# Graph attention on one core: edges in chunks of 128 and nodes in groups of 128 in place of 125, and another order of the front

## The chip, the cores and the metric

The kernel runs on one core of one Trainium2 chip, with its five engines (TensorE or PE, VectorE or DVE, ScalarE or ACT, GpSimd or POOL, SyncE or SP) and 16 DMA engines. The metric is the device time of one execution in microseconds (us). The kernel before took 1191.2 us, the median of three runs (1190.28 to 1200.01).

## What is computed

One layer of graph attention with a layer norm ahead of it, for 6250 nodes of 256 features and 106250 edges (src, dst, 64 edge features), with the edges sorted by dst:

```python
h = jnp.maximum(_layernorm(x, axis=-1), 0.0)
# inside _L0_gnn_ref:
z = h @ W.T
a_src, a_dst, a_e = (A[0, :F_OUT], A[0, F_OUT:2 * F_OUT], A[0, 2 * F_OUT:])
logits = z[src] @ a_src + z[dst] @ a_dst + e_feat @ a_e
e = jax.nn.leaky_relu(logits, ALPHA)
m = jax.ops.segment_max(e, dst, num_segments=N)
ex = jnp.exp(e - m[dst])
alpha = ex / jax.ops.segment_sum(ex, dst, num_segments=N)[dst]
h_out = jax.ops.segment_sum(alpha[:, None] * z[src], dst, num_segments=N)
return x + h_out
```

The kernel never gathers z. It uses s = h·(Wᵀa_src) and d = h·(Wᵀa_dst) per node, sums alpha-weighted rows of h, and multiplies the sum of a node by Wᵀ at the end.

## The kernel before, in words

**The front** normalizes all nodes. x lies in SBUF as 125 partitions of 50 rows ("columns" of nodes below), and five steps take ten columns each. In a step VectorE makes statistics and a chain of small operations (`normal`, lines 464 to 521), ScalarE a square root in the middle of that chain (`root`) and then ten ReLUs into `hs` (`relu`). s and d of six columns come from TensorE: three pairs are turned (`turn`), copied to SBUF by ScalarE (`move`) and multiplied by two vectors (`dots`); s of the other four comes from one VectorE operation each, with a running sum (`dot`, line 433), and their d later (line 1072). Then SP stores the ten columns, as rows of 258 numbers (h, a 1, s), to `node_table` in DRAM (line 255). `hs` lies in slots 1 to 3 of the tile `gathered_rows`, so the gathers may use only slot 0 until the late d are made.

Meanwhile GpSimd makes constants and identities, converts lists of edges' ends (`listed`, line 279; loaded on ScalarE's queue, line 370, behind the weights) and lines of dst (lines 282 to 286), from which a flag is made that says whether edges are sorted and every chunk lies near its group of nodes. With the flag at 0 `sorted_path` runs.

**The sorted path** goes through blocks of G = 17 chunks of 125 edges. For each block GpSimd issues 17 indirect DMAs (line 778), each of which brings 128 rows of `node_table` to 128 partitions; `index` is 128 partitions wide and its last three rows are zeros from a memset (line 782). Four slots hold four blocks; a slot is given back by `slot_free` when the window's first sums are done. VectorE adds the landed s to the edges' term (line 1020), TensorE turns the result into lines (837), VectorE scans for each node's maximum over 64 places both ways (1029, 1031), TensorE turns that back (878), ScalarE takes the exponential (935). VectorE then makes 29 matrices of weights per window of 125 nodes (`wts`, line 997: where a column number equals the edge's node, the exponential, otherwise 0), and TensorE multiplies each with 257 columns of the gathered rows into `acc` (line 820). The window's result is divided (928), turned (845), multiplied by Wᵀ (853), added to x (1057) and stored (753). ScalarE also makes 0/1 rows of dst for the d of the edges (913, 918).

Chunk c lies at place c + 1 of the blocks, so 850 chunks need 51 blocks: the last has one chunk and no gathers. Every engine runs its own instruction list in the order written here; waits are on semaphores. A loop of four blocks is unrolled by hand in `steps`.

## Time and profile before

| | us |
|---|---|
| median of three runs | 1191.2 |
| profiled execution | 1191.78 |
| its span | 1190.0 |
| GpSimd busy | 825.9 (69%) |
| TensorE busy | 970.6 (82%) |
| VectorE busy | 745.0 (63%) |
| ScalarE busy | 473.0 (40%) |
| first gather issued | 83.85 |
| last gather issued | 1157.16 |

The span runs from the first to the last instruction. Busy time does not contain instructions of an engine's sequencer, such as waits and the issue of DMAs; a gather on GpSimd counts as busy while its descriptors are made, not while its rows travel. Mean granted clock of TensorE is 0.877 of full speed.

### The profile page before, as it was taken

To read this page: it belongs to the slowest core of one execution; us is meant where nothing else is said; L and a number is where in the kernel's file an instruction comes from. 1 tells how busy PE (TensorE), PEld (TensorE's weight loads), DVE (VectorE), ACT (ScalarE), POOL (GpSimd) and SP (SyncE) were. 2 spreads that over 40 slices of the span, in tenths; PEclk is the share of its full clock that TensorE was granted. 3 is DMA by queue.
4 is the path that set the end of the run, shared out by engine and by line. 5 is a ranking of instruction groups with operands and counts; after the bars stand their busy time and mean duration, and the time that the engine had idled before them with its cause. 6 is when DMAs were issued, how large, how long until landed. Compare 5 with 4: busy or idle time off the path is not lost.

```text
span 1190.0 us, 17774 instructions
## 1 busy us (share of the span) xinstructions
PE 970.6 (82%) x5054; PEld 790.3 (66%) x5054; DVE 745.0 (63%) x2668; ACT 473.0 (40%) x597; POOL 825.9 (69%) x871
## 2 busy tenths in 40 slices
PE   2854779978889888898878898988798879898996
PEld 1743567766777676676767676766676767676774
DVE  2854457667566575665756666667476566575764
ACT  2647324334343253432534434434343343343530
POOL 1217777777777777777777777777777777777760
PEclk9555798998989898998998898989898989889899
DMA  9457665766756657666676575665665756657550
GB/s 236 143 176 185 162 176 153 181 167 150 197 152 169 177 154 172 173 166 171 160 186 161 153 191 151 171 177 154 169 173 152 194 152 169 178 153 193 150 138 18
DMA packets 177759, 196.39 MB, mean 165 GB/s; under 512 B 128235, under 2 KB 141999, under 8 KB 177102
## 3 DMA queue, kind: packets, MB, share of 16 engines
q0 software_dynamic: 40800, 112.34, 35.8%
q1 hardware_dynamic: 134264, 82.65, 27.3%
q10 hardware_dynamic: 2672, 1.15, 0.5%
q8 instruction: 9, 0.15, 0.1%
q14 instruction: 14, 0.11, 0.0%
HBM read 182.96 MB, written 13.53 MB: 165 GB/s over the span
## 4 chain that ended last, share of the span: by engine, by line
POOL 66%; issue 22%; PE 3%; DVE 1%; POOLq 0%; DMA 0%; ACT 0%; DVEq 0%
POOL gathered_rows L778 66%; PE acc L820 3%; DMA gathered_rows<-node_table,index 0%; DVE wts L997 0%; PE z_ps L853 0%; POOLq L776 0%; POOLq L702 0%; PE turn_bank L837 0%; POOLq L60 0%; PE aggT_ps L845 0%; POOLq L713 0%; ACT ex L935 0%; PE turn_bank L878 0%; DVE leaky L1042 0%; DVE below L1045 0%
## 5 line engine op out<-in xcount | busy, mean ns | idle before, releaser
L778 POOL DMA_INDIRECT gathered_rows<-node_table,index x850 | 814.6, 958 | 259.8 <-issue 258.7
L820 PE MATMUL acc<-gathered_rows,wts 125*125 125x257 f32 x2876 | 754.8, 420 | 75.9 <-DVE wts L997 62.4
L820 PEld LDWEIGHTS acc<-gathered_rows,wts 125*125 125x125 f32 x2876 | 585.3, 209 | 199.9 <-DVE wts L997 75.0
L997 DVE TENSOR_SCALAR wts<-iota,rel,ex 125x125 f32<-125x125 f32 x1438 | 372.9, 365 | 14.6 <-ACT ex L935 14.6
L913 ACT ACTIVATE apart<-dst_bc,id_now 125x2125 bf16<-125x2125 int16 x153 | 188.2, 1293 | 8.5 <-DMA dst_wide<-dst_pad 7.8
L918 ACT ACTIVATE is_dst<-apart,one_col 125x2125 bf16<-125x2125 bf16 x153 | 188.3, 1294 | 6.9 <-PE d_ps L806 5.0
L935 ACT ACTIVATE ex<-below 125x17 f32<-125x17 f32 x51 | 11.1, 218 | 400.6 <-DVE below L1045 380.2
L1020 DVE TENSOR_TENSOR r<-gathered_rows,ee 125x17 f32<-125x17 f32 x50 | 9.1, 183 | 217.0 <-DMA gathered_rows<-node_table,index 216.9
L928 ACT ACTIVATE agg<-acc,den 125x256 f32<-125x256 f32 x50 | 23.7, 473 | 185.4 <-DVE den L1007 185.4
L806 PE MATMUL d_ps<-d_now,is_dst 125*125 125x3 bf16 x1452 | 95.3, 200 | 1.5 <-DVE d_now L962 1.5
L806 PEld LDWEIGHTS d_ps<-d_now,is_dst 125*125 125x125 bf16 x1452 | 90.9, 142 | 3.1 <-DVE d_now L962 1.7
L837 PE MATMUL turn_bank<-ident,r 125*17 125x125 f32 x153 | 28.5, 301 | 69.1 <-DVE r L1020 56.8
L837 PEld LDWEIGHTS turn_bank<-ident,r 125*17 125x17 f32 x153 | 13.3, 102 | 84.8 <-DVE r L1020 62.2
L1029 DVE TENSOR_TENSOR_SCAN fwd<-cut,turn_bank 17x188 f32<-17x188 f32 x51 | 27.2, 534 | 57.9 <-PE turn_bank L837 57.9
L977 DVE TENSOR_TENSOR ef_a<-ef,ae_ps 125x1088 f32<-125x1088 f32 x50 | 63.4, 1268 | 0.0
L983 DVE TENSOR_REDUCE ee<-ef_a 125x17 f32<-125x1088 f32 x50 | 63.3, 1266 | 0.0
L1039 DVE TENSOR_TENSOR both<-turn_bank,d_dst 125x17 f32<-125x17 f32 x51 | 9.0, 176 | 81.7 <-PE turn_bank L878 81.7
L853 PE MATMUL z_ps<-WT,aggT 128*125 128x256 f32 x200 | 52.0, 382 | 0.5 <-ACT aggT L931 0.5
L931 ACT COPY aggT<-aggT_ps 128x250 f32<-128x250 f32 x50 | 18.4, 368 | 66.0 <-PE aggT_ps L845 66.0
L853 PEld LDWEIGHTS z_ps<-WT,aggT 128*125 128x125 f32 x200 | 37.5, 188 | 6.6 <-ACT aggT L931 0.7
L379 ACT ACTIVATE gathered_rows<-x_all,shift,rstd 125x256 f32<-125x256 f32 x50 | 27.3, 596 | 5.4 <-DVE shift L519 5.4
L845 PE MATMUL aggT_ps<-ident,agg 125*128 125x125 f32 x100 | 19.8, 280 | 10.7 <-ACT agg L928 10.7
(111 smaller groups left out, 422.2 us busy)
## 6 DMA issues: line engine op xcount, KB each, us to landing
dst_bc<-dst_pad SPq DMA_DIRECT2D x51, 531.2 KB
ef<-in_edge_attr SPq DMA_DIRECT2D x50, 476.0 KB
gathered_rows<-node_table,index POOLq DMA_INDIRECT x850
node_table<-gathered_rows SPq DMA_DIRECT2D x5, 1128.8 KB
x_all<-in_x SPq DMA_DIRECT2D x10, 560.0 KB
x_now<-in_x SPq DMA_DIRECT2D x50, 112.0 KB
out<-o SPq DMA_DIRECT2D x50, 112.0 KB
ef<-in_edge_attr SPq DMA_DIRECT2D x50, 55.2 KB
```

The costliest lines, as they stand in the source:

```text
L379: nc.scalar.activation(hs[:, NT * k.c + j, 0:F], x_all[:, bass.ds(k.times(NT, j), 1), :] .rearrange("p a f -> p (a f)"), ACT.Relu, bias=sh ...
L778: pool.indirect_dma_start(out=rows[:, s, j, :], **on_row(table, index[:, s, j:j + 1])).then_inc(gathered[s], 16)
L806: mm = nc.tensor.matmul(d_ps[:, h, 3 * b:3 * b + 3], one_hot, d3_now[:, h, w, :], start=(n == 0), stop=(n == len(hot) - 1))
L820: mm = nc.tensor.matmul(acc[:, w.c % 2, 0:F + 1], wts[:, n, :], rows[0:CH, chunk // G % UNROLL, chunk % G, 0:F + 1], start=(n == first), s ...
L837: mm = nc.tensor.transpose(three_ps[:, CH * n:CH * n + CH], r[:, h, n:n + G], ident[0:CH, 0:CH])
L853: mm = nc.tensor.matmul(z_ps[:], aggT[:, c, :], WT[:, c, :], start=(c == 0), stop=(c == KF - 1))
L913: nc.scalar.activation(apart[:, to], dst_bc[0:WN, h, of], ACT.Abs, scale=-1.0, bias=id_now[:, h, w:w + 1]).then_inc(apart_made, 1)
L918: nc.scalar.activation(is_dst[:, to], apart[:, to], ACT.Relu, scale=-1.0, bias=one_col[:]).then_inc(is_dst_made, 1)
L977: nc.vector.tensor_tensor(ef_a[:], ef[:, h], ae_ps[:].unsqueeze(1).broadcast_to([CH, G, FE]), ALU.mult).then_inc(ef_a_made, 1)
L983: nc.vector.tensor_reduce(ee[:, h, :], ef_a[:], AX.X, ALU.add).then_inc(ee_made, 1)
L997: ins = nc.vector.tensor_scalar(wts[:, n, :], iota[:, at:at + WN], rel[:, h, b:b + 1], ex[:, h, b:b + 1], ALU.is_equal, ALU.mult)
L1029: nc.vector.tensor_tensor_scan(fwd[:, 1:HALO + CH], cut[:, h, 0:HALO + CH - 1], wide_ps[:, 1:HALO + CH], -BIG, ALU.add, ALU.max)
```

## The change

Edges go in chunks of 128 and nodes in windows of 128: 831 chunks (the last with 10 edges) in 49 windows (the last with 106 nodes) and 49 blocks. All 128 indices of a gather are real, so the memset of `index` goes; the last block gathers 15 chunks. A place c + 1 for the last chunk now lies in the last block that gathers. The split of SP's DMAs into 112 and 13 partitions goes in the sorted path. d travels to DRAM in rows of 125 and back in rows of 128.

The front keeps its 125 partitions of 50 columns (`PN`, `TN`). Of a step's ten columns TensorE now takes four (two pairs), GpSimd makes s of two (`dots` on GpSimd: a product of 512 columns and eight halving sums), VectorE keeps four. d of GpSimd's columns joins the late ones: 30 in place of 20. SP loads two steps of x, waits for the weights, then loads the rest; it stores steps 0 and 1 ahead of its wait for the line of dst16. The ends of the last chunk come in two more small DMAs on ScalarE's queue.

```diff
-    WN = CH = 125
-    NW, NC = N // WN, E // CH
+    PN = 125
+    TN, EP = N // PN, E // PN
+    WN = CH = 128
+    NW, NC = -(-N // WN), -(-E // CH)
+    LAST_N, LAST_E = N - WN * (NW - 1), E - CH * (NC - 1)
-    NP, ON_PE = 3, 6
-    ON_DVE = NT - ON_PE
+    NP, ON_PE, ON_POOL = 2, 4, 2
+    ON_DVE = NT - ON_PE - ON_POOL
-    G = NC // NW
-    NB = NW + 1
+    G = -(-NC // NW)
+    NB = NW
-        late_d = [NT * k + ON_PE + j for k in range(NS) for j in range(ON_DVE)]
+        late_d = [NT * k + j for k in range(NS) for j in range(ON_PE, NT)]
...
+                    load(0)
+                    load(1)
+                    sp.wait_ge(weights_in, 48)
+                    for k in range(2, NS):
                         load(k)
...
+                    store(0)
+                    store(1)
                     sp.wait_ge(pads_out, 16 * 5)
                     sp.wait_ge(line16_made, 1)
                     sp.dma_start(line_of(dst16_pad[CH:CH + E]), line16[:]).then_inc(line16_out, 16)
...
+                    for k in range(2, NS):
+                        store(k)
...
+                    def dots(k):
+
+                        pool.wait_ge(h_made, NT * k + ON_PE + ON_POOL)
+                        if k:
+                            pool.wait_ge(pool_dots, k)
+                        t = NT * k + ON_PE
+                        nc.gpsimd.tensor_tensor(products[:], hs[:, t:t + ON_POOL, 0:F],
+                                                uv_bc[:, 0:1, :].broadcast_to([PN, ON_POOL, F]), ALU.mult).then_inc(pool_product, 1)
+                        for n, half in enumerate((128, 64, 32, 16, 8, 4, 2, 1)):
+                            pool.wait_ge(pool_product, 8 * k + n + 1)
+                            done, into = (pool_dots, hs[:, t:t + ON_POOL, S:S + 1]) if half == 1 else (
+                                pool_product, products[:, :, 0:half])
+                            nc.gpsimd.tensor_tensor(into, products[:, :, 0:half], products[:, :, half:2 * half],
+                                                    ALU.add).then_inc(done, 1)
+
+                    pool.wait_ge(uv_bc_kept, 1)
+                    dots(0)
+                    dots(1)
                     pool.wait_ge(line_in, 48)
...
+                    for k in range(2, NS):
+                        dots(k)
...
                         turn(k, 0)
                         turn(k, 1)
                         dots(k, 0)
-                        turn(k, 2)
                         dots(k, 1)
-                        dots(k, 2)
...
-                        move(k, 2)
                         relu(k, 8)
                         relu(k, 9)
...
-                    if has(k, 0, NW):
-                        for p, n in ((0, FRONT_P), (FRONT_P, CH - FRONT_P)):
-                            sp.dma_start(ef[p:p + n, h], edge_attr[bass.ds(edges, GE), :].rearrange(
-                                "(g p) c -> p g c", p=CH)[p:p + n]).then_inc(loaded[h], 16)
+                    if has(k, 1, NW):
+                        sp.dma_start(ef[:, h], edge_attr[bass.ds(edges, GE), :].rearrange(
+                            "(g p) c -> p g c", p=CH)).then_inc(loaded[h], 16)
...
-                    for j in range(G):
+                    for j in range(G if has(k, 1, NW) else IN_LAST):
                         pool.indirect_dma_start(out=rows[:, s, j, :],
                                                 **on_row(table, index[:, s, j:j + 1])).then_inc(gathered[s], 16)
...
-                    nc.gpsimd.memset(index[:], 0).then_inc(index_cleared, 1)
                     pool.sem_inc(slot_free, 1)
...
-                    last = k.i is None and k.c == NB - 1
-                    if last:
-                        wide(k)
```

Three places show how this moves instructions. GpSimd in the front, after its constants; `listed` holds the edges' ends, `line` dst. Before:

```order
L276 CAST iota<-iota_i 125x375
L279 CAST rows_f<-listed 85x1250 x2
L282 CAST line<-line 125x850
L283 CAST line_f<-line 125x914
L285 TENSOR_TENSOR rise<-line_f 125x850
L286 TENSOR_TENSOR rise<-line_f 125x850
```

Now, up to the second step's product (the same nine follow for it, then the four line operations, then 27 more for steps 2 to 4):

```order
L304 CAST rows_f<-listed 83x1280 x2
L312 TENSOR_TENSOR products<-gathered_rows,uv_bc 125x512
L318 TENSOR_TENSOR products<-products 125x2x128
L318 TENSOR_TENSOR products<-products 125x2x64
L318 TENSOR_TENSOR products<-products 125x2x32
L318 TENSOR_TENSOR products<-products 125x2x16
L318 TENSOR_TENSOR products<-products 125x2x8
L318 TENSOR_TENSOR products<-products 125x2x4
L318 TENSOR_TENSOR products<-products 125x2x2
L318 TENSOR_TENSOR gathered_rows<-products 125x2
L312 TENSOR_TENSOR products<-gathered_rows,uv_bc 125x512
```

The line operations moved behind 18 operations that wait for ReLUs of steps 0 and 1.

ScalarE in one step of the front (`hT` is a turned pair, `nt_std` the root for the next step, the last two rows s and d of TensorE's columns). Before:

```order
L379 ACTIVATE gathered_rows<-x_all,shift,rstd 125x256 x2
L385 COPY hT<-turn_ps 128x500
L379 ACTIVATE gathered_rows<-x_all,shift,rstd 125x256 x2
L373 ACTIVATE nt_std<-nt_var 125x10
L385 COPY hT<-turn_ps 128x500
L379 ACTIVATE gathered_rows<-x_all,shift,rstd 125x256 x4
L403 COPY gathered_rows<-dots_ps 125x6
L404 COPY d_all<-dots_ps 125x6
```

Now:

```order
L426 ACTIVATE gathered_rows<-x_all,shift,rstd 125x256 x2
L432 COPY hT<-turn_ps 128x500
L426 ACTIVATE gathered_rows<-x_all,shift,rstd 125x256 x2
L420 ACTIVATE nt_std<-nt_var 125x10
L426 ACTIVATE gathered_rows<-x_all,shift,rstd 125x256 x4
L449 COPY gathered_rows<-dots_ps 125x4
L450 COPY d_all<-dots_ps 125x4
```

The copy behind the root is gone; the ReLUs follow the root.

TensorE at the end of the sorted path (`turn_bank<-ident,r` turns the logits to lines, `turn_bank<-ident,top` the maxima back, `z_ps` is the product with Wᵀ). Before:

```order
L837 MATMUL turn_bank<-ident,r 17x125 x3
L820 MATMUL acc<-gathered_rows,wts 125x257 x12
L845 MATMUL aggT_ps<-ident,agg 128x125 x2
L820 MATMUL acc<-gathered_rows,wts 125x257 x5
L853 MATMUL z_ps<-WT,aggT 125x256 x2
L820 MATMUL acc<-gathered_rows,wts 125x257 x5
L878 MATMUL turn_bank<-ident,top 125x17
L820 MATMUL acc<-gathered_rows,wts 125x257
L845 MATMUL aggT_ps<-ident,agg 128x125 x2
L853 MATMUL z_ps<-WT,aggT 125x256 x2
```

Now:

```order
L948 MATMUL turn_bank<-ident,top 128x17
L893 MATMUL acc<-gathered_rows,wts 128x257 x19
L918 MATMUL aggT_ps<-ident,agg 128x128 x2
L893 MATMUL acc<-gathered_rows,wts 128x257 x5
L926 MATMUL z_ps<-WT,aggT 128x256 x2
L893 MATMUL acc<-gathered_rows,wts 128x257 x4
L918 MATMUL aggT_ps<-ident,agg 128x128 x2
L926 MATMUL z_ps<-WT,aggT 128x256 x2
```

Behind the last transpose of the maxima there are now all sums of the last window, and ahead of them no further transpose of r.

## Rows read from the trace of the kernel before

**Rows 1.** Page, chain of work that ended last: share of the span by engine.

```profile
POOL 66%; issue 22%; PE 3%; DVE 1%; POOLq 0%; DMA 0%; ACT 0%; DVEq 0%
```

**Rows 2.** Groups: line, engine, operation, out<-in, xcount | busy us, mean ns | idle before.

```profile
L778 POOL DMA_INDIRECT gathered_rows<-node_table,index x850 | 814.6, 958 | 259.8 <-issue 258.7 <-ACT index L896 1.1
...
L1020 DVE TENSOR_TENSOR r<-gathered_rows,ee 125x17 f32<-125x17 f32 x50 | 9.1, 183 | 217.0 <-DMA gathered_rows<-node_table,index 216.9
...
L1072 DVE CUSTOM_DVE_ANT_0 product<-gathered_rows,uv_bc 125x256 f32<-125x256 f32 x20 | 7.0, 417 | 0.0
```

**Rows 3.** Gather stretch: us, then PE, PEld, DVE, ACT, POOL busy, PEclk, DMA.

```profile
84.00:1157.00 1073.00, 901.72 (x4731) 730.11 (x4732) 685.62 (x2435) 431.10 (x500) 814.31 (x850) 0.89 0.65 168
```

**Rows 4.** Timeline, GpSimd, gathers: start, us, line, operation, xcount [idle before <-releaser].

```profile
83.85 1.24 POOL L778 DMA_INDIRECT gathered_rows<-node_table,index  x1 [1.14 <-ACT index L896]
...
88.01 1.07 POOL L778 DMA_INDIRECT gathered_rows<-node_table,index  x1 [0.31 <-issue]
...
610.49 1.04 POOL L778 DMA_INDIRECT gathered_rows<-node_table,index  x1 [0.30 <-issue]
...
1156.21 0.95 POOL L778 DMA_INDIRECT gathered_rows<-node_table,index  x1 [0.31 <-issue]
```

**Rows 5.** Timeline, VectorE, tail.

```profile
1158.93 0.18 DVE L1020 TENSOR_TENSOR r<-gathered_rows,ee 125x17 f32<-125x17 f32 x1 [4.13 <-DMA gathered_rows<-node_table,index]
```

**Rows 6.** Timeline, TensorE, tail.

```profile
1177.35 2.34 PE L820 MATMUL acc<-gathered_rows,wts 125*125 125x257 f32 x10
...
1181.30 0.70 PE L820 MATMUL acc<-gathered_rows,wts 125*125 125x257 f32 x2 [1.41 <-DVE wts L997]
```

**Rows 7.** Timeline, ScalarE (ACTq: its queue's DMA issues), front.

```profile
4.36 17.76 ACTq L370 DMA_DIRECT2D listed<-in_dst  x2
...
27.46 1.09 ACT L379 ACTIVATE gathered_rows<-x_all,shift,rstd 125x256 f32<-125x256 f32 x2 [1.16 <-DVE shift L519]
...
35.77 1.09 ACT L379 ACTIVATE gathered_rows<-x_all,shift,rstd 125x256 f32<-125x256 f32 x2 [1.29 <-DVE shift L519]
...
46.77 1.09 ACT L379 ACTIVATE gathered_rows<-x_all,shift,rstd 125x256 f32<-125x256 f32 x2 [0.99 <-DVE shift L519]
...
57.88 1.09 ACT L379 ACTIVATE gathered_rows<-x_all,shift,rstd 125x256 f32<-125x256 f32 x2 [0.99 <-DVE shift L519]
...
63.08 0.20 ACT L373 ACTIVATE nt_std<-nt_var 125x10 f32<-125x10 f32 x1
...
64.14 1.09 ACT L379 ACTIVATE gathered_rows<-x_all,shift,rstd 125x256 f32<-125x256 f32 x2
66.23 1.09 ACT L379 ACTIVATE gathered_rows<-x_all,shift,rstd 125x256 f32<-125x256 f32 x2 [0.99 <-DVE shift L519]
...
68.98 1.09 ACT L379 ACTIVATE gathered_rows<-x_all,shift,rstd 125x256 f32<-125x256 f32 x2
...
75.18 0.17 ACT L403 COPY gathered_rows<-dots_ps 125x6 f32<-125x6 f32 x1 [1.60 <-PE dots_ps L330]
```

**Rows 8.** Timeline, VectorE, front and first block.

```profile
42.17 1.90 DVE L499 TENSOR_SCALAR nt_var<-nt_sq_all 125x10 f32<-125x10 f32 x1
...
50.70 0.17 DVE L499 TENSOR_SCALAR nt_var<-nt_sq_all 125x10 f32<-125x10 f32 x1
...
108.76 0.18 DVE L1020 TENSOR_TENSOR r<-gathered_rows,ee 125x17 f32<-125x17 f32 x1 [1.24 <-DMA gathered_rows<-node_table,index]
```

**Rows 9.** Timeline, GpSimd, front.

```profile
37.43 1.23 POOL L279 CAST rows_f<-listed 85x1250 f32<-85x1250 int32 x1 [3.66 <-DMA listed<-in_dst]
...
40.51 1.60 POOL L285 TENSOR_TENSOR rise<-line_f 125x850 f32<-125x850 f32 x1
42.07 1.98 POOL L286 TENSOR_TENSOR rise<-line_f 125x850 f32<-125x850 f32 x1
```

**Rows 10.** Timeline, VectorE, weights and `cut` of one window.

```profile
607.49 7.47 DVE L997 TENSOR_SCALAR wts<-iota,rel,ex 125x125 f32<-125x125 f32 x29 [0.28 <-ACT ex L935]
...
616.73 0.27 DVE L980 TENSOR_SCALAR cut<-fall 17x252 f32<-17x252 f32 x1
```

More of the change, by code:

```diff
@@ L370, in _ @@
                             act.dma_start(listed[p:p + n, s], ends[p:p + n]).then_inc(rows_in[s], 16)
+                    act.wait_ge(src_set, 1)
+                    for given, into in ((src, src_all[0:LAST_E, NC - 1:NC]), (dst, last_i[:])):
+                        act.dma_start(into, given[E - LAST_E:E].rearrange("(p a) -> p a", a=1)).then_inc(last_in, 16)
                     def root(k):
@@ L427, in dot @@
                     def dot(k, j):
[L429 removed]
+                        first = ON_PE + ON_POOL
+                        wait(dve, h_made, k.times(NT, first + j + 1))
                         if ON_DVE * k.c + j >= 2:
                             wait(dve, dots_made, k.times(ON_DVE, j - 1))
[L432 removed]
+                        t = NT * k.c + first + j
                         nc.vector.tensor_tensor_reduce(junk[:, j % 2, :], hs[:, t, 0:F], uv_bc[:, 0, :],
@@ L710, in has, with window_rows, loads_to @@
             return k.i is not None or 0 <= k.c + d < n
+        def window_rows(w):
+            if w.i is None and w.c == NW - 1:
+                return ((0, LAST_N // 16 * 16), (LAST_N // 16 * 16, LAST_N % 16))
+            return ((0, WN),)
+        def loads_to(k):
+            if k.i is None and k.c == NW - 1:
+                return 16 * (3 * k.turns(2, 2) + 1)
+            return 16 * 3 * k.turns(2, 2)
         def if_sorted(engine, body):
@@ L795, in targets @@
                     wait(pe, d_kept, k.times(1, -1))
-                    here = [b for b in range(G) if k.i is not None or k.c < 2 or G * k.c - 1 + b < NC]
+                    here = [b for b in range(G) if k.i is not None or G * k.c - 1 + b < NC]
                     for b in here:
@@ L870, in one @@
                         outer(k.plus(-2))
-                    if has(k, 0, NB) and not last:
+                    if has(k, 0, NB):
                         wide(k)
@@ L894, in indices @@
                 def indices(k):
-                    nc.scalar.copy(index[0:CH, k.c % UNROLL, :], src_all[:, bass.ds(k.times(G), G)]).then_inc(index_made, 1)
+                    nc.scalar.copy(index[:, k.c % UNROLL, :], src_all[:, bass.ds(k.times(G), G)]).then_inc(index_made, 1)
                 views = ((slice(0, GE), slice(0, GE), 1),
@@ L904, in one_hots @@
                     h = k.c % 2
-                    n_loads = 4
-                    if has(k, 0, NW):
-                        act.wait_ge(loaded[h], 16 * n_loads * k.turns(2, 2))
-                    else:
-                        act.wait_ge(loaded[h], 16 * (n_loads * k.turns(2) + 2))
+                    act.wait_ge(loaded[h], loads_to(k))
                     wait(act, is_dst_made, k.times(3))
@@ L966, in edge_terms @@
                     h = k.c % 2
-                    n_loads = 4
-                    if has(k, 0, NW):
-                        dve.wait_ge(loaded[h], 16 * n_loads * k.turns(2, 2))
-                    else:
-                        dve.wait_ge(loaded[h], 16 * (n_loads * k.turns(2) + 2))
+                    dve.wait_ge(loaded[h], loads_to(k))
                     wait(dve, fall_made, k.times(2))
@@ L1003, in one @@
                     if has(k, -2, NW):
-                        dve.wait_ge(wts_used, k.times(5, -6))
+                        dve.wait_ge(wts_used, k.times(5, -6 if has(k, -1, NW) else -7))
                         nc.vector.tensor_scalar(den[:, 0:1], acc[:, h, F:F + 1], TINY, None, ALU.max).then_inc(den_made, 1)
@@ L1017, in one @@
                         s = k.c % UNROLL
-                        dve.wait_ge(gathered[s], 16 * G * k.turns(UNROLL, UNROLL))
+                        dve.wait_ge(gathered[s], 16 * G * k.turns(UNROLL, UNROLL) - (0 if has(k, 1, NW) else 16 * (G - IN_LAST)))
                         dve.wait_ge(ee_made, k.times(1, 1))
@@ L1053, in one @@
                     if has(k, -2, NW):
-                        wait(dve, x_now_in[h], 32 * k.turns(2))
+                        wait(dve, x_now_in[h], 16 * k.turns(2) + (0 if has(k, -1, NW) else 16))
                         dve.wait_ge(z_made, k.times(1, -1))
-                        wait(dve, stored[h], 32 * k.turns(2, -2))
+                        wait(dve, stored[h], 16 * k.turns(2, -2))
                         nc.vector.tensor_tensor(o[:, h, :], z_ps[:], x_now[:, h, :], ALU.add).then_inc(o_made, 1)
```

159 lines of the change are left out of this document (93 added, 66 removed).

## The prediction

> **What bounds the kernel now.** Read the chain of waits first [rows 1]: GpSimd's own work is 66% of it and "issue", time in which the engine waited for nothing that the profile shows, another 22%. The groups by line name the work [rows 2]: 850 indirect gathers, 814.6 us busy at 958 ns, with 258.7 us of "issue" between them. Then the stretch table [rows 3]: between 84 and 1157 us GpSimd's busy time is the gathers' 814.3 us and nothing else, while TensorE is busy 901.7 of 1073 us, VectorE 685.6 and ScalarE 431.1. TensorE's figure is larger, but it waits for VectorE's weights, and VectorE waits for gathers (216.9 us at line 1020 [rows 2]); GpSimd waits for nobody. GpSimd's timeline shows the beat [rows 4]: one gather of 0.95 us, longer in places, then 0.30 us, from 83.85 us to 1157.16 us without a break; the last starts at 1156.21 and ends 0.95 later; (1157.16 - 83.85 + 0.30) / 850 = 1.263 us a gather. So the program has three parts that add up: a front of 83.85 us, 850 x 1.263 us of gathers, and a tail of 32.8 us after the last gather is issued. What the gather stretch's other engines do is covered as long as GpSimd stays the slowest.
>
> The profiled execution took 1191.78 us with a span of 1190.0, so 1.8 us lie around the span; it is 0.6 us over the median of 1191.2. The sum is made against 1191.78.
>
> **Gathers.** A gather moves 128 rows before and after: the tile and the index were already 128 partitions wide, with three filler indices, and the order shows 128x258 in both kernels. Only their number falls, from 850 to ceil(106250 / 128) = 831, the last group having 15. 19 x 1.263 = **-24.0 us**; with the shortest beat, 1.25 us [rows 4], it is -23.8, so the bounds are close. The number of gathers in a full group stays 17, and with it the 21.5 us that the other engines have for a window. Their work per window grows by 128/125 at most (ScalarE's 0/1 rows, VectorE's weights), 2.4% of at most 901.7/1073 of the stretch: still covered by GpSimd. If the cover went, TensorE would be the next bound, and it would need 18% more work for that.
>
> **Tail.** Before, chunk 849 falls into a 51st block that has no gathers; VectorE and TensorE pass through its whole chain once more at the end (TensorE's order shows one more transpose of r and of top, and one more matmul into acc). After, the block of the last gathers is the last. From the row that adds the landed s column (1158.93 [rows 5]) to the end are 31.1 us. What remains: up to the end of the second-last group of sums, 1177.35 + 2.34 = 1179.69 [rows 6], 20.8 us, less one of 22 matmul pairs (0.23 us); then what followed the final sums, 1190.0 - 1182.00 [rows 6], 8.0 us. That is 28.5, so **-2.6 us**; bounds 0 (the sums are no earlier) and -4.
>
> **Front.** Four terms, each an estimate from rows.
> The start: ScalarE is held in its own DMA issue until 4.36 + 17.76 = 22.1 us, and its first ReLU is at 27.46 [rows 7]. Weights on an emptier queue land sooner, but ScalarE's stall is with the index rows behind them, and those keep their number (1,700 to 1,660 rows of 500 or 512 bytes) and their place; two small DMAs come behind, and wait for the same room. SP now waits for the weights before it loads x's third to fifth step, which VectorE needs only later. I take -0.8 us; bounds +2 (two more issues) and -8 (most of the stall goes).
> The steps: ScalarE's step drops the third of its copies, which stands between the root's end, 63.08 + 0.20 = 63.28, and the next ReLU at 64.14: 0.86 us [rows 7], four times 3.4. Against it GpSimd now runs nine tensor operations per step, 1,022 columns. Two of 850 columns took 1.60 and 1.98 us [rows 9], so 1.9 to 2.4 us and nine fixed costs, together about 4 us (2.8 to 6.6). While those ran, VectorE's small operations stretched, one of 0.17 to 1.90 us [rows 8]. Half of the 3.4 is given back: -1.7, bounds -3.4 and +3.
> Step 1 took 46.77 - 35.77 = 11.0 us against 66.23 - 57.88 = 8.35 [rows 7]; that is the stretching by the line casts and differences. They now follow two rounds of dots, and so fall into step 2, where TensorE turns the index rows and VectorE waits anyway. I take -2; bounds -4 and +1.
> The last store: now it leaves at ScalarE's copy, 75.18 us, after 1.60 us of waiting for TensorE's third pair [rows 7], which is gone; next late is GpSimd's round of dots. It starts at the sixth ReLU, 68.98 + 1.09 = 70.1 [rows 7], and with 4 us ends at 74.1: -1.1, bounds -2.3 and +1.5.
> Sum **-5.6 us**. The memset of the index tile goes, for which ScalarE's first index copy waited and through that the first gather (1.14 us behind the copy [rows 4]): **-0.3**, bounds 0 and -1.
>
> **What is covered.** VectorE makes 30 late dots in place of 20: 10 x 7.0 / 20 = 3.5 us (line 1072, [rows 2]), before the first block. There it had 1.24 us to spare (its row at 108.76 in [rows 8]), so the first block comes 2.2 us later; the first slot is wanted back four groups, 86 us, after the first gather, and VectorE waits 4.3 us a window (216.9 / 50), so it costs nothing. SP's split DMAs of 112 and 13 partitions become one of 128: SP is no bound. In the front SP's waits for stores 0 and 1 now stand ahead of dst16's; that transfer is wanted only at the end of the front.
>
> **The sum**: 1191.8 - 24.0 - 2.6 - 5.6 - 0.3 = **1159.3 us**, taken as 1159. First gather at about 78, last one issued at about 1127.
>
> **Rivals.**
> 1. *The weights instruction lames the gathers* (slower side). At 125 columns a weights instruction takes 7.47 / 29 = 0.258 us; `cut`, with 252 columns, took 0.27 [rows 10], twice the columns in the same time. If an even 128 lets the weights run as `cut` does, two columns a tick, VectorE could keep GpSimd from writing its row descriptors. Gathers beside the weights now take up to 1.04 in place of 0.95 [rows 4], and 1.07 beside unbroken two-input dots (88.01). About 6 gathers a window lie there: at 1.07 each, 6 x 49 x 0.10 = +29 us, 1188; at the worst seen, 1.24 (the first gather [rows 4]), 6 x 49 x 0.27 = +79, 1238. It decides from 0.039 us on the mean gather (32.5 / 831). Against it: the weights disturb the gathers already at 125 columns, as they would if they ran in that way now and needed their fixed time for two scalars per partition. 6%, two thirds of it slower than before. The Trainium skill (VectorE: DVE Perf Modes, Mode 2×_2P) lets an odd size take that mode where source and target agree, as 125 and 125 do; by that rule the mode does not change and the gathers stay as they are. Its SBUF page (SBUF — State Buffer, Who interferes with whom) says that such an instruction shuts GpSimd out for its whole length; no row here shows so hard a block.
> 2. *GpSimd's dots set the front.* At 6.6 us a round, from 38.7 (end of the index cast [rows 9]): two rounds, 5.5 us of line work, three rounds, 77.2 us against 75.2, and at 8 us, 84.2. The front then loses 2 to 9 us: 1167 to 1174. For it: nine dependent operations, whose fixed cost no row shows. 12%.
> 3. *ScalarE's stall goes too*: the first ReLU at 19 to 20 in place of 27, but the index rows still land near 37 and TensorE wants them in step 2, so some 12 us in all: 1153. 8%.
> 4. *A gather's time follows its real rows*: the three fillers cost nothing now, and a gather of 128 takes 128/125. Then 831 x 1.293 = 1074.6 us against 1073.6, no gain there, and 1184. Against it: GpSimd's time is for descriptors, and those are 128 in both. 2%.
>
> **How the numbers follow.** My forecast has 72%. The range 1150 to 1172 takes in the front's bounds that lie together around it, case 3 and the nearer half of case 2, and leaves out the rest of 2, and 1 and 4. A difference under 1% (11.9 us) can't be told from none. Faster by more: the forecast, 2 and 3, 92%. Within 1%: 4 and a third of 1, 4%. Slower: the rest of 1, 4%.
>
> **What the profile after would show.** Right: 831 gathers, at 1.25 to 1.27 us a beat with no releaser but "issue"; the first near 78 us; 30 us or less from the last one's end to the span's end; one transpose of r fewer after it. Wrong: a mean gather of over 0.97 us and weights under 0.22 us (rival 1); SP's last stores released by GpSimd's last sum, later than 75 us (2); ScalarE's first ReLU before 22 us (3); gathers of 0.98 us everywhere, also where VectorE is idle (4). The forecast fails if the first gather is later than 84 us, since then the front's four terms are wrong together.

## The result, and the profile after

The changed kernel took 1157.0 us, the median of four runs (1156.73 to 1157.71), beside 1192.24 for the kernel before, run four times beside it: ratio 0.9697, 95% interval 0.9667 to 0.9726, 35.2 us less. Its profiled execution took 1157.06 us with a span of 1155.3; the span before was 1190.0. The 34.7 us between the two spans come from these places:

| part | before, us | after, us | change | forecast |
|---|---|---|---|---|
| front, to the first gather | 83.85 | 72.30 | -11.55 | -5.9 |
| gathers, first to end of last | 1073.3 | 1051.5 | -21.9 | -24.0 |
| tail, end of last gather to end | 32.84 | 31.55 | -1.3 | -2.6 |

The time was forecast to 2 us, the parts less well: the front gave 5.6 us more, the other two 3.4 us less. That the sum came so near is in part luck.

The page of the changed kernel: gathers, TensorE's sums, the weights, VectorE's wait for the gathers; then the chain of waits by engine.

```profile
L852 POOL DMA_INDIRECT gathered_rows<-node_table,index x831 | 798.5, 961 | 261.3 <-issue 252.9
L893 PE MATMUL acc<-gathered_rows,wts 128*128 128x257 f32 x2814 | 752.6, 426 | 120.8 <-DVE wts L1058 108.0
L1058 DVE TENSOR_SCALAR wts<-iota,rel,ex 128x128 f32<-128x128 f32 x1407 | 367.6, 364 | 14.0 <-ACT ex L1001 13.4
L1081 DVE TENSOR_TENSOR r<-gathered_rows,ee 128x17 f32<-128x17 f32 x49 | 9.0, 183 | 240.5 <-DMA gathered_rows<-node_table,index 240.5
...
POOL 66%; issue 22%; PE 4%; DVE 1%; DMA 0%; POOLq 0%; ACT 0%; ACTq 0%; DVEq 0%
```

Beside [rows 1, 2], the chain is as it was: gathers and the time between them. All but the first wait for "issue" alone (the other 8.4 us are the first one's wait for ScalarE), and VectorE waits for them longer than before.

GpSimd's timeline after: its last round of sums, the first gathers, one beside no late dot, one near the end.

```profile
59.29 1.18 POOL L312 TENSOR_TENSOR products<-gathered_rows,uv_bc 125x512 f32<-125x512 f32 x1 [3.24 <-ACT gathered_rows L426]
60.55 3.09 POOL L318 TENSOR_TENSOR products<-products 125x256 f32<-125x256 f32 x7
63.72 0.20 POOL L318 TENSOR_TENSOR gathered_rows<-products 125x2 f32<-125x2 f32 x1
72.30 1.24 POOL L852 DMA_INDIRECT gathered_rows<-node_table,index  x1 [8.39 <-ACT index L966]
...
79.50 1.07 POOL L852 DMA_INDIRECT gathered_rows<-node_table,index  x1 [0.30 <-issue]
...
83.65 0.95 POOL L852 DMA_INDIRECT gathered_rows<-node_table,index  x1 [0.30 <-issue]
...
1122.81 0.95 POOL L852 DMA_INDIRECT gathered_rows<-node_table,index  x1 [0.30 <-issue]
```

(1123.76 - 72.30 + 0.30) / 831 = 1.266 us a gather, against 1.263 [rows 4]. The second takes 1.20 us and the third to eighth 1.07 or 1.08, while VectorE makes its 30 late dots (72.08 to 82.52 us).

ScalarE's timeline after: its DMA issue, and the first ReLU pair of each step.

```profile
3.82 6.45 ACTq L413 DMA_DIRECT2D listed<-in_dst  x2
...
17.60 1.09 ACT L426 ACTIVATE gathered_rows<-x_all,shift,rstd 125x256 f32<-125x256 f32 x2 [2.22 <-DVE shift L573]
...
25.13 1.09 ACT L426 ACTIVATE gathered_rows<-x_all,shift,rstd 125x256 f32<-125x256 f32 x2 [0.99 <-DVE shift L573]
...
34.67 1.09 ACT L426 ACTIVATE gathered_rows<-x_all,shift,rstd 125x256 f32<-125x256 f32 x2 [3.16 <-DVE shift L573]
...
47.34 1.09 ACT L426 ACTIVATE gathered_rows<-x_all,shift,rstd 125x256 f32<-125x256 f32 x2 [6.29 <-DVE shift L573]
...
55.37 1.09 ACT L426 ACTIVATE gathered_rows<-x_all,shift,rstd 125x256 f32<-125x256 f32 x2 [1.65 <-DVE shift L573]
...
61.90 0.17 ACT L449 COPY gathered_rows<-dots_ps 125x4 f32<-125x4 f32 x1 [0.25 <-PE dots_ps L375]
```

Against [rows 7], the long issue shrank from 17.76 to 6.45 us and the first ReLU came 9.9 us earlier. The five steps took 7.5, 9.5, 12.7, 8.0 and 6.5 us, in all 44.3 where it had been 47.7 (8.3, 11.0, 11.1, 8.4, 8.9). Step 2 grew. From the copy of s to the first gather it is 10.4 us, before 8.7: the store waits for GpSimd's last sum, which ends at 63.92, 1.85 us behind the copy's end.

### The profile page after: what moved, and what is told of

Same layout as the page of the kernel before. It is cut to its first block, busy times and chain, and to the rows that moved or that the text cites. A ratio compares the mean times of both kernels' runs of the same rounds, so it can differ in the third digit from the quotient of the medians.

```text
span 1155.3 us, 16836 instructions
## 1 busy us (share of the span) xinstructions
PE 898.5 (78%) x4885; PEld 726.4 (63%) x4885; DVE 740.9 (64%) x2628; ACT 461.1 (40%) x575; POOL 830.1 (72%) x897
## 3 DMA queue, kind: packets, MB, share of 16 engines
q0 software_dynamic: 39888, 109.82, 33.9%
## 4 chain that ended last, share of the span: by engine, by line
POOL 66%; issue 22%; PE 4%; DVE 1%; DMA 0%; POOLq 0%; ACT 0%; ACTq 0%; DVEq 0%
POOL gathered_rows L852 66%; PE acc L893 3%; DVE wts L1058 1%; DMA gathered_rows<-node_table,index 0%; PE z_ps L926 0%; POOLq L850 0%; PE turn_bank L910 0%; PE aggT_ps L918 0%; DVE ef_a L1038 0%; POOLq L60 0%; ACT agg L994 0%; POOLq L759 0%; ACT ex L1001 0%; ACTq L782 0%; DVE o L1118 0%
## 5 line engine op out<-in xcount | busy, mean ns | idle before, releaser
L893 PE MATMUL acc<-gathered_rows,wts 128*128 128x257 f32 x2814 | 752.6, 426 | 120.8 <-DVE wts L1058 108.0
L893 PEld LDWEIGHTS acc<-gathered_rows,wts 128*128 128x128 f32 x2814 | 588.5, 215 | 239.7 <-DVE wts L1058 115.0
L1058 DVE TENSOR_SCALAR wts<-iota,rel,ex 128x128 f32<-128x128 f32 x1407 | 367.6, 364 | 14.0 <-ACT ex L1001 13.4
L979 ACT ACTIVATE apart<-dst_bc,id_now 128x2176 bf16<-128x2176 int16 x147 | 184.1, 1315 | 8.0 <-DMA dst_wide<-dst_pad 7.5
L984 ACT ACTIVATE is_dst<-apart,one_col 128x2176 bf16<-128x2176 bf16 x147 | 184.2, 1316 | 2.5 <-PE d_ps L879 0.5
L1038 DVE TENSOR_TENSOR ef_a<-ef,ae_ps 128x1088 f32<-128x1088 f32 x49 | 62.1, 1268 | 0.0
L1044 DVE TENSOR_REDUCE ee<-ef_a 128x17 f32<-128x1088 f32 x49 | 62.0, 1265 | 0.0
L926 PE MATMUL z_ps<-WT,aggT 128*128 128x256 f32 x196 | 50.4, 380 | 0.5 <-ACT aggT L997 0.5
L1090 DVE TENSOR_TENSOR_SCAN fwd<-cut,turn_bank 17x191 f32<-17x191 f32 x49 | 26.4, 539 | 35.8 <-PE turn_bank L910 35.8
L879 PE MATMUL d_ps<-d_now,is_dst 128*128 128x3 bf16 x1419 | 43.3, 165 | 1.8 <-DVE d_now L1027 1.8
L879 PEld LDWEIGHTS d_ps<-d_now,is_dst 128*128 128x128 bf16 x1419 | 39.0, 96 | 3.3 <-DVE d_now L1027 1.9
L426 ACT ACTIVATE gathered_rows<-x_all,shift,rstd 125x256 f32<-125x256 f32 x50 | 27.2, 595 | 14.3 <-DVE shift L573 14.3
```

The costliest lines, as they stand in the source:

```text
L426: nc.scalar.activation(hs[:, NT * k.c + j, 0:F], x_all[:, bass.ds(k.times(NT, j), 1), :] .rearrange("p a f -> p (a f)"), ACT.Relu, bias=sh ...
L879: mm = nc.tensor.matmul(d_ps[:, h, 3 * b:3 * b + 3], one_hot, d3_now[:, h, w, :], start=(n == 0), stop=(n == len(hot) - 1))
L893: mm = nc.tensor.matmul(acc[:, w.c % 2, 0:F + 1], wts[:, n, :], rows[0:CH, chunk // G % UNROLL, chunk % G, 0:F + 1], start=(n == first), s ...
L926: mm = nc.tensor.matmul(z_ps[:], aggT[:, c, :], WT[:, c, :], start=(c == 0), stop=(c == KF - 1))
L979: nc.scalar.activation(apart[:, to], dst_bc[0:WN, h, of], ACT.Abs, scale=-1.0, bias=id_now[:, h, w:w + 1]).then_inc(apart_made, 1)
L984: nc.scalar.activation(is_dst[:, to], apart[:, to], ACT.Relu, scale=-1.0, bias=one_col[:]).then_inc(is_dst_made, 1)
```

## The experiments

Median, first ReLU and first gather of the kernels that ran more than once (two with smaller gathers, one run each, stand further below). The ratio is to the kernel before on the same chip; ReLU and gather are of one profiled execution, and two such executions of the changed kernel differ by 2.1 us in the first gather (72.30 and 70.18).

| kernel | median us | ratio, 95% interval | first ReLU | first gather |
|---|---|---|---|---|
| changed kernel, again | 1158.38 | 0.9702, 0.9668 to 0.9735 | 17.53 | 70.18 |
| changed, SP does not wait | 1167.42 | 0.977, 0.9738 to 0.9802 | 27.63 | 80.72 |
| before, SP waits | 1185.59 | 0.9917, 0.9889 to 0.9944 | 19.54 | 74.12 |
| before, broadcast to 128 | 1188.98 | 0.9959, 0.9943 to 0.9974 | 22.39 | 77.94 |
| chunks alone | 1165.03 | 0.9758, 0.9728 to 0.9788 | 27.88 | 81.93 |
| changed, line work early | 1154.65 | 0.9679, 0.965 to 0.9708 | 17.58 | 70.43 |
| changed, no GpSimd sums | 1152.54 | 0.9657, 0.9639 to 0.9674 | 17.65 | 64.40 |
| that, three copies | 1155.64 | 0.9683, 0.9652 to 0.9713 | 17.34 | 69.32 |
| before, gathers of 125 rows | 1410.41 | 1.1821, 1.1797 to 1.1845 | 27.30 | 83.80 |
| before, 128 columns for d | 1193.52 | 0.9999, 0.9988 to 1.001 | 28.54 | 85.09 |

### Why ScalarE started 9.9 us earlier

```diff
                     load(1)
-                    sp.wait_ge(weights_in, 48)
                     for k in range(2, NS):
```

> The changed kernel without SP's wait for the weights: all twenty loads of x are issued in a row again. What it tells apart is why ScalarE's queue issued its list rows by 11.2 us after the change and by 22.1 us before, and why the first ReLU therefore starts at 17.6 us and not at 27.5. Theory A (the wait keeps x out of the way of ScalarE's small rows): ScalarE's issue again ends at 20 us or later, the first ReLU starts at 25 to 28 us, the first gather 5 to 10 us later than 72.3, time 1162 to 1167 us. Theory B (the vector broadcast to 128 partitions in place of 125 runs over all 16 DMA engines and lands sooner): first ReLU stays at 17 to 19 us, time 1156 to 1158.

The kernel before with that wait added:

```diff
-                    for k in range(NS):
+                    load(0)
+                    load(1)
+                    sp.wait_ge(weights_in, 48)
+                    for k in range(2, NS):
                         load(k)
```

> The kernel before, with one change: SP loads two steps of x, waits for the weights, then loads the rest. Theory A (the wait): ScalarE's issue ends near 11 us, first ReLU at 17 to 19 us in place of 27.5, and the time falls by 5 to 10 us, to 1182 to 1187. Theory B (the broadcast's 128 partitions): no change, first ReLU at 26 to 28 us, 1190 to 1193.

The kernel before with the other broadcast:

```diff
-        ae_bc = sb("ae_bc", [WN, FE], F32)
+        ae_bc = sb("ae_bc", [128, FE], F32)
...
-... .partition_broadcast(WN)).then_inc(weights_in, 16)
+... .partition_broadcast(128)).then_inc(weights_in, 16)
```

> The kernel before, with one change: the vector of the edge features is broadcast to 128 partitions in place of 125. Theory A (SP's wait): nothing moves, first ReLU at 26 to 28 us, 1190 to 1193. Theory B (the 128 partitions): first ReLU at 17 to 20 us, time 1182 to 1187.

ScalarE in the changed kernel without the wait:

```profile
4.31 13.92 ACTq L412 DMA_DIRECT2D listed<-in_dst  x2
18.27 1.95 ACTq L415 DMA_DIRECT2D src_all<-in_src  x1
20.24 2.06 ACTq L415 DMA_DIRECT2D last_i<-in_dst  x1
...
27.63 1.09 ACT L425 ACTIVATE gathered_rows<-x_all,shift,rstd 125x256 f32<-125x256 f32 x2 [1.16 <-DVE shift L572]
```

In the kernel before with the wait (the table load is ScalarE's first work of its own, released by the weights' last piece, the broadcast):

```profile
4.33 6.66 ACTq L373 DMA_DIRECT2D listed<-in_dst  x2
...
14.30 1.28 ACT L412 ACT_TABLE_LOAD   x1 [14.30 <-DMA ae_bc<-in_A]
...
19.54 1.09 ACT L382 ACTIVATE gathered_rows<-x_all,shift,rstd 125x256 f32<-125x256 f32 x2 [1.16 <-DVE shift L522]
```

In the kernel before with the broadcast to 128 partitions:

```profile
3.88 13.17 ACTq L370 DMA_DIRECT2D listed<-in_dst  x2
...
22.39 1.09 ACT L379 ACTIVATE gathered_rows<-x_all,shift,rstd 125x256 f32<-125x256 f32 x2 [1.16 <-DVE shift L519]
```

TensorE's first products, released by the same landing, in the kernel before with its own broadcast and with that to 128 partitions:

```profile
15.20 1.84 PE L296 MATMUL small_ps<-a_col,w_sb 128*128 128x2 f32 x8 [15.20 <-DMA ae_bc<-in_A]
...
9.91 1.84 PE L296 MATMUL small_ps<-a_col,w_sb 128*128 128x2 f32 x8 [9.91 <-DMA ae_bc<-in_A]
```

Both theories hold a part. The wait ends ScalarE's issue at 11 us whatever the broadcast (6.45 and 6.66 us in place of 13 to 18), which brings the first ReLU 7.9 us forward by itself; then the weights are late, at 14.3 us. The broadcast to 128 lands them near 10 us and by itself brings 5.1 us (the issue is 4.6 us shorter). In the changed kernel without the wait those 5.1 us are gone again, since two more small DMAs stand behind in the stalled queue, 1.95 and 2.06 us, and the issue ahead of them takes 0.75 us more. The changed kernel has both and starts at 17.6; the kernel before with both was not run.

The Trainium skill (DMA: Bandwidth & Descriptors, Why a DMA increments its semaphore by 16 and not by 1) says that a transfer is split over the largest number of engines up to 16 that divides its slowest dimension; by that rule 5 for 125 partitions and 16 for 128. The earlier landing agrees; no row here shows the engines.

While x flows, ScalarE's queue (q10) moves about one packet for each of SP's (q1). Packets, MB and share of the DMA engines from 12 to 16 us in the kernel before:

```profile
q1 hardware_dynamic: 215, 0.94, 93.7%
q10 hardware_dynamic: 214, 0.10, 12.0%
```

The same stretch in the changed kernel, where SP, after its pause, is only taking up its loads again:

```profile
q10 hardware_dynamic: 1104, 0.55, 67.8%
q1 hardware_dynamic: 131, 0.52, 47.9%
```

So the list of src is cast at 15.82 us in place of 32.54, and that of dst at 29.60 in place of 37.43 [rows 9]. This is not yet why the issue ends sooner: from 8 to 12 us q10 moved 241 packets in the kernel before and 240 in that with the wait, and yet the issue was over at 22 us in the one and at 11 in the other. What held the issue itself stays open.

### What the rest of the front is worth

The chunks with the old front (three pairs, no GpSimd sums, all of x in a row, the old order of stores):

```diff
-    NP, ON_PE, ON_POOL = 2, 4, 2
+    NP, ON_PE, ON_POOL = 3, 6, 0
...
-                    load(0)
-                    load(1)
-                    sp.wait_ge(weights_in, 48)
-                    for k in range(2, NS):
+                    for k in range(NS):
                         load(k)
```

> Chunks and windows of 128 with the old front: TensorE makes s of six columns and VectorE of four, GpSimd none, SP loads all of x in a row and stores in the old order; the vector of the edge features goes to 128 partitions. My theory (19 gathers fewer and a short tail are -22 and -1.3 us, and the front is worth the rest): 1192 - 23 = 1167 to 1169 us, gathers at a beat of 1.265 us from a first one at 82 to 85 us. Rival (the front is worth little, its 11.5 us would have been had from the chunks, for instance by their 128 partitions): first gather at 72 to 76 us, time 1157 to 1161.

The median is 28.4 us under before's: 2 us better than I expected, though the first gather is at 81.93. Between its profile and that of the kernel before lie -1.9 us in the front, -22.2 in the gathers and -3.0 in the tail; I had put the tail at -1.3. The new front without its wait has its first gather at 80.72, so pairs, GpSimd's sums and store order together bring 1.2 us there. That is less than two executions differ by, and in the whole time they bring nothing that can be told from none (ratio 0.977 with them, 0.9758 without). The wait is worth the other 8.4 (10.5 by the second execution of the changed kernel).

GpSimd's line work moved ahead of the sums of step 1:

```diff
+                    cast(0)
                     pool.wait_ge(uv_bc_kept, 1)
                     dots(0)
-                    dots(1)
+                    cast(1)
                     pool.wait_ge(line_in, 48)
...
+                    dots(1)
                     for k in range(2, NS):
```

> The changed kernel with GpSimd's front work in another order: the cast of src, the sums of step 0, the cast of dst, the line of dst (two casts, two differences, 5.7 us), then the sums of steps 1 to 4; so the line work runs at about 30 to 36 us and no longer at 40.4 to 46.1 us, behind which VectorE's chain of step 2 stretched. My theory (that chain stretches only because GpSimd's two-input operations run beside it): step 2 falls from 12.7 to 8.5 to 10 us, step 1 grows by at most 1 us since the sums of step 0 now lie beside its chain, the last sum of GpSimd ends earlier, first gather at 69 to 71 us, time 1153.5 to 1156. Rival (step 2 is long for another reason, such as the turns of the lists on TensorE that stand in it): step 2 stays at 12 to 13 us, first gather 72 to 73 us, time 1156 to 1158.

Step 2 fell from 12.7 to 8.3 us, a little more than expected, but step 0 went from 7.5 to 8.8 and step 1 from 9.5 to 10.8: 1.9 us are left at the first gather, and by the intervals no certain gain. The stretch went with GpSimd's work to the steps that now lie beside it. The changed kernel's repeat says the same: there step 2 took 7.9 us and step 3 9.8, with the first gather at 70.18, so that 2 us in this place are within what executions differ by.

GpSimd's sums left to VectorE:

```diff
-    NP, ON_PE, ON_POOL = 2, 4, 2
+    NP, ON_PE, ON_POOL = 2, 4, 0
```

> The changed kernel without GpSimd's sums: VectorE makes s of six columns a step, TensorE of four, GpSimd of none. What I hold (the five rounds cost the stretch that they bring to VectorE, and the last store's wait of 1.2 us): VectorE has ten operations of 0.43 us more, part of them while it waits for the root; first gather at 70 to 73 us, time 1154 to 1157.5, so no loss. Rival (GpSimd's help is what shortens the front): each step is longer by up to 0.9 us, first gather 75 to 77 us, time 1159 to 1162.

GpSimd's timeline in it, the line work and the first gather:

```profile
35.30 1.60 POOL L308 TENSOR_TENSOR rise<-line_f 125x850 f32<-125x850 f32 x1
36.86 2.02 POOL L309 TENSOR_TENSOR rise<-line_f 125x850 f32<-125x850 f32 x1
64.40 1.23 POOL L830 DMA_INDIRECT gathered_rows<-node_table,index  x1 [25.52 <-ACT index L944]
```

VectorE beside the second of those differences, and later:

```profile
36.95 1.97 DVE L524 TENSOR_TENSOR nt_sq<-stats 125x10 f32<-125x10 f32 x1
...
45.39 0.17 DVE L524 TENSOR_TENSOR nt_sq<-stats 125x10 f32<-125x10 f32 x1
```

This version has the lowest median: 1152.54 us, 3.4% under before. Its interval ends at 0.9674; the changed kernel's ratio is 0.9697 and 0.9702 in its two measurements, with intervals that begin at 0.9667 and 0.9668, so that its lead in the whole time is not quite certain. From first ReLU to first gather it takes 46.75 us, the changed kernel 54.70 and 52.65: in these profiles the help of GpSimd costs 6 to 8 us. The operation of 1.97 us shows how: VectorE's 0.17 us lasts as long as GpSimd's operation beside it. Without the sums this happens twice (the other time 1.22 us at 16.13, beside the cast of src). With them, in step 2 of the changed kernel, VectorE's chain behind the root had

```profile
42.68 1.56 DVE L566 TENSOR_TENSOR nt_step<-nt_ratio,nt_inv 125x10 f32<-125x10 f32 x1
44.27 1.90 DVE L569 SCALAR_TENSOR_TENSOR rstd<-nt_step,nt_inv 125x10 f32<-125x10 f32 x1
46.20 1.10 DVE L573 SCALAR_TENSOR_TENSOR shift<-nt_sum,rstd 125x10 f32<-125x10 f32 x1
```

and ScalarE's ReLU waited 6.29 us for the last of them. Beside these three GpSimd had

```profile
42.48 1.73 POOL L328 TENSOR_TENSOR rise<-line_f 125x850 f32<-125x850 f32 x1
44.17 1.97 POOL L329 TENSOR_TENSOR rise<-line_f 125x850 f32<-125x850 f32 x1
46.10 1.18 POOL L312 TENSOR_TENSOR products<-gathered_rows,uv_bc 125x512 f32<-125x512 f32 x1
```

Two of the three are differences of the line work, which this version has too; the sums of steps 0 and 1, which stand ahead of them, had pushed them onto the chain that ScalarE waits for. The Trainium skill (SBUF — State Buffer, Who interferes with whom) says that a VectorE instruction with two SBUF inputs contends with a GpSimd one that reads SBUF; here the trace agrees. Two inputs are not the whole condition: `nt_var`, which reads one tile, was stretched too, to 1.90 us in the kernel before [rows 8].

With three pairs in place of two:

```diff
-    NP, ON_PE, ON_POOL = 2, 4, 0
+    NP, ON_PE, ON_POOL = 3, 6, 0
...
                         dots(k, 0)
+                        turn(k, 2)
                         dots(k, 1)
+                        dots(k, 2)
```

> The kernel without GpSimd's sums once more, but with three pairs of columns on TensorE (six columns, three copies on ScalarE a step) and four on VectorE, in place of two pairs and six columns. It prices the third copy, which the prediction put at 3.4 us over five steps. Prediction's theory (ScalarE is busy through each step, so a copy more lengthens it by what it takes): first gather 3 to 4 us later than with two pairs, 67.5 to 68.5 us, time 1155 to 1157. Rival (in the version with two pairs ScalarE waits for VectorE's chain, which carries six sums a step; with four there the chain ends sooner and pays for the copy): first gather at 63.5 to 65.5 us, time 1151 to 1153.5.

From first ReLU to first gather 51.98 us, 5.2 more than with two pairs. In it is the wait of the last step for TensorE's pair, 1.59 us again in place of 0.26, which the prediction counted under the last store; without that 3.9 are left for the third copy, beside the forecast 3.4. The first gather, at 69.32, is 0.8 us later than this theory's range; the rival falls.

The changed kernel unedited, on the same chip:

> The changed kernel once more, unedited, beside the version with three copies, so that their ratios to the kernel before come from one chip. Both theories: 1156 to 1158.5 us, ratio 0.968 to 0.972, first gather at 72 to 73 us.

Its median is within the expectation, its first gather 2 us earlier. The new division of labour (two pairs and GpSimd's sums, 0.9702) and the old one with the early start (0.9683) can't be told apart.

### What sets a gather's time

```diff
-                        pool.indirect_dma_start(out=rows[:, s, j, :],
-                                                **on_row(table, index[:, s, j:j + 1])) ...
+                        pool.indirect_dma_start(out=rows[0:CH, s, j, :],
+                                                **on_row(table, index[0:CH, s, j:j + 1])) ...
```

> The kernel before, with gathers of 125 rows in place of 128: the three rows whose index is 0 and which nobody reads are no longer brought. My theory (a gather costs GpSimd the same whatever its rows, so the number of gathers counts): beat 1.263 us as before, time 1191 to 1194. Rival (the cost follows the rows): beat 1.263 x 125/128 = 1.233 us, 850 x 0.030 = 25 us less, time 1166 to 1169.

Both theories fell: without its three fillers a gather is slower. GpSimd's packets and gathers on the page:

```profile
q0 software_dynamic: 108800, 110.64, 35.9%
...
L778 POOL DMA_INDIRECT gathered_rows<-node_table,index x850 | 1030.0, 1212 | 259.8 <-issue 258.5
```

The packets of the kernel before:

```profile
q0 software_dynamic: 40800, 112.34, 35.8%
```

108800 / 850 = 128 packets a gather, where 128 rows make 40800 / 850 = 48 (39888 / 831 after the change too), and 1212 ns in place of 958. So two more sizes, the rows beyond them left out, in the same two lines with 112 and 64 for CH:

> The kernel before with gathers of 112 rows in place of 128; rows 112 to 124 of every chunk are left out of the sums (slot 0 is set to zero at the start, so that they are numbers). Gathers of 128 rows took 958 ns on GpSimd and went out in 48 packets each, gathers of 125 rows 1212 ns and 128 packets. Theory C (the time follows the packets, and a multiple of 16 rows goes in few): 42 packets, 930 to 950 ns, the whole at 1170 to 1185 us. Theory D (only the full 128 partitions go in few): about 112 packets, 1.15 to 1.21 us, the whole near 1360 to 1410 us. Theory E (rows count): 840 ns.

> The same with gathers of 64 rows; rows 64 to 124 of every chunk are left out of the sums. By the two points so far (48 packets 958 ns, 128 packets 1212 ns) a packet costs 3.2 ns and a gather 806 ns without any. Theory C: 24 packets, about 880 ns, the whole near 1125 us. Theory D: 64 packets, about 1010 ns. Theory E (rows count): 480 ns, and then another engine bounds the kernel, at 1000 to 1080 us.

112 rows:

```profile
q0 software_dynamic: 40800, 98.30, 32.1%
...
L782 POOL DMA_INDIRECT gathered_rows<-node_table,index x850 | 808.2, 951 | 259.8 <-issue 258.7
```

64 rows:

```profile
q0 software_dynamic: 27200, 56.20, 21.0%
...
L782 POOL DMA_INDIRECT gathered_rows<-node_table,index x850 | 782.9, 921 | 260.1 <-issue 258.9
```

112 rows make 48 packets and not the 42 of theory C, 64 make 32 and not 24. Half the rows save 37 ns of 958, so rows hardly count, and theory E falls; the number of packets goes with the time, but not on the line that I drew through two points (64 rows: 880 ns expected, 921 measured). The whole took 1186.84 and 1171.58 us, one run each. The first is 2 us above theory C's range; the second missed 1125, since its beat was 1.226 us, its first gather came at 90.88 after the added clearing, and its tail was 4 us longer. The three sizes that are multiples of 16 are cheap, 125 is not; no size between was tried.

### Weights of 128 columns

```diff
-                        hot = [(is_dst[:, CH * b:CH * b + CH], 1)]
+                        hot = [(is_dst[:, CH * b:CH * b + 128], 1)]
```

> The kernel before, with 128 columns in place of 125 as the weights of all but the last of the matmuls that sum d of a block's edges (three columns of the next chunk are loaded with each, and what they give is not read). It asks whether 128 columns alone make the weight load shorter, as the changed kernel's trace has it (96 ns in place of 142 ns). If the column count does it: mean 95 to 100 ns, TensorE busy some 40 us less, and no change of the time, 1190 to 1194, since gathers bound the kernel. If something else does (128 partitions of the contraction, or other traffic): 140 to 145 ns.

The kernel before, then this one:

```profile
L806 PEld LDWEIGHTS d_ps<-d_now,is_dst 125*125 125x125 bf16 x1452 | 90.9, 142 | 3.1 <-DVE d_now L962 1.7
...
L806 PEld LDWEIGHTS d_ps<-d_now,is_dst 125*128 125x128 bf16 (+1 forms) x1452 | 42.2, 99 | 3.4 <-DVE d_now L962 1.9
```

The changed kernel has 96 ns. The column count does it. TensorE's busy time falls by 47 us (970.6 to 923.3), and the kernel gains nothing in time. The Trainium skill (TensorE: Matmul & The Clock Gate, Weight-path perf modes) says that weights load fast at 128 columns of a type other than fp32, and the trace agrees: the bf16 weights gained, while the fp32 weights of acc took 209 ns with 125 columns and 215 with 128.

## Why the prediction was right, step by step

The bound was read rightly: gathers set the pace before and after. The nearness of the sum, 2.2 us, is luck in part. The start of the front gave 9.1 us more than forecast; steps, store and the memset gave 3.4 less, gathers 2.1 less and the tail 1.3 less. Two of the signs that I gave for being right did not come: the first gather is at 72.30 and not near 78, and from the last one's end it is 31.55 us and not 30 or less.

**Gathers.** Forecast -24.0, measured -21.9. The mechanism is as argued: their number counts, their length does not change where nothing runs beside them. The missing 2 us are the beat, 1.266 for 1.263. 0.7 us of them lie in the first eight gathers (8.9 us in sum, before 8.25), of which all eight in place of four take over 1 us, beside the late dots, now 30; I had costed the ten more at nothing because VectorE has time. VectorE had it (it still waited 5.1 us at the first block), but beside its dots most of GpSimd's gathers take 1.07 in place of 0.95 us. The rest, 1.5 us, is spread: 789.6 us for the other 823, 0.959 each, where it had been 0.958. (A slip: TensorE had 19% to spare and not 18, 1073 / 901.7.)

**The start of the front** was mis-sized: -0.8 forecast, -9.9 measured, outside my bound of -8. The step that failed reads "ScalarE's stall is with the index rows behind them, and those keep their number". I judged by ScalarE's queue alone; what the runs showed is that SP's pause frees it (-7.9 alone) and the even broadcast too (-5.1 alone). Rival 3 is what came: its sign, a first ReLU before 22 us, and its 12 us for the front (measured 11.55); I had given it 8%. Its total of 1153 was missed mainly because gathers and tail gave 3.4 us less. What it took for granted, that the index rows still land near 37 us, did not hold: dst was cast at 29.60.

**The steps.** "They now follow two rounds of dots, and so fall into step 2, where TensorE turns the index rows and VectorE waits anyway": VectorE did not wait there, and step 2 grew by 1.6 us. The sum of steps and store was forecast at -4.8 and is -1.7. The third copy was sized well (3.9 for 3.4, and 1.3 of the last step's wait). What I undersized is what GpSimd's sums take back: 6 to 8 us, not half of 3.4. They took 4.4 to 4.9 us a round, near the estimated 4; the cost is the chain that they stretch or push the line work onto. Gain and cost together are +0.7 to +2.7, not -1.7: with three copies and no sums, the old division of labour, first ReLU to first gather is 51.98 us, and in the kernel before it was 56.39. What gave these 4.4 us was not taken apart.

**The last store.** The sign of rival 2 came in part: it was GpSimd's last sum that released the last store, at 63.9 and not later than 75 us, because everything began earlier. The term of -0.3 for the index tile's memset was not measured by itself; from the copy of s to the first gather the versions without sums take 8.5 and 8.6 us, the kernel before 8.7.

**Tail.** Forecast -2.6, measured -1.3. The landed column comes 2.56 us after the last gather (before 1.77). From there to the end it is 28.98 us, forecast 28.5, but with TensorE slowed: its granted clock in the changed kernel (columns as in [rows 3]) falls in two neighbouring stretches,

```profile
1131.30:1135.30 4.00, 2.96 (x10) 2.46 (x11) 4.00 (x17) 0.00 (x0) 0.00 (x0) 0.79 0.00 0
1135.30:1139.30 4.00, 4.00 (x16) 3.36 (x15) 2.92 (x13) 0.47 (x1) 0.00 (x0) 0.78 0.10 32
```

that is, for part of them to 0.50, from 2.4 to 1.2 GHz, and TensorE's sums last accordingly:

```profile
1132.34 10.59 PE L893 MATMUL acc<-gathered_rows,wts 128*128 128x257 f32 x38 [2.94 <-DVE wts L1058]
```

With chunks alone the same place stays at full clock:

```profile
1142.90:1146.90 4.00, 4.00 (x20) 3.50 (x19) 4.00 (x17) 0.00 (x0) 0.00 (x0) 1.00 0.00 0
...
1141.65 5.91 PE L869 MATMUL acc<-gathered_rows,wts 128*128 128x257 f32 x26 [2.95 <-DVE wts L1034]
```

(the same 38 sums take 8.9 us there), and from the landed column to the end there are 27.3 us. Before this TensorE had waited for the weights in both kernels, 2.94 us in the one and 2.95 in the other; why the clock fell in one is not shown. One pair of profiles does not fix this term: from the last gather's end to the end it is 32.8 to 35.8 us in the kernel before and its versions with the wait, the broadcast and 128 columns for d, and 29.9 to 31.6 in the seven profiles with the new sorted path. The forecast -2.6 lies within what these give.

**The rivals.** Rival 1 is refuted by the weights' line and the gathers beside them: 367.6 us for 1407, 0.261 us each, where it had been 0.259, so the even 128 did not double their rate; and the gathers that lie wholly beside the weights took 0.975 us in the mean, where it had been 0.972. Its premise was weak from the start: it set 0.258 us, the pace of the weights, beside 0.27, the length of a single `cut`; a single weights instruction lasts 0.364 us. Rival 4 is refuted by 0.95 us elsewhere in both kernels, and by the gathers of 64 rows. Of what it held against itself, 128 descriptors in both, the page shows only that packets are the same, 48 a gather.

## What to carry to other kernels

Price a front by experiment on its start: what one queue issues early can hold another engine's first instruction for 10 us, and here a wait put into the queue with the large loads paid more than all the rearranged arithmetic. Work moved to an idle GpSimd is not free when VectorE has a chain of small operations beside it: each may last as long as GpSimd's. Try 128 partitions, filler rows and all, before an odd number: the gather and the broadcast of 125 were both slower here.

## What the runs showed that I had not expected

- A gather of 125 rows goes out in 128 packets and costs 1212 ns, one of 128 rows 48 packets and 958 ns: three fillers save 217 us in this kernel (1410.41 against 1193.13).
- GpSimd's time for a gather falls only from 958 to 921 ns when half its rows are left out.
- Loading 128 bf16 columns takes 96 to 99 ns, 125 columns 142 ns.
- A broadcast to 128 partitions in place of 125 landed at 9.9 in place of 15.2 us in the front.
